# FFN 0 of a four-layer attention and FFN kernel: the order of GpSimd's and VectorE's work in a round, and where the weight preparation lies

### Which function is being tuned?

```python
x = x + L0_xattn(layernorm(x), ctx, ...)
x = x + L0_ffn(layernorm(x), ...)        # FFN 0: the stage that is changed
x = x + L1_xattn(...);  x = x + L1_ffn(...)   # FFN 1: 4-bit weights and inputs
x = x + L2_xattn(...);  x = x + L2_ffn(...)   # FFN 2: 8-bit weights and inputs
x = x + L3_xattn(...);  x = x + L3_ffn(...)   # FFN 3: ternary weights, 8-bit inputs

def L0_ffn(x, gate_w, wg, wu, wd, sg, su, sd):      # E = 8 experts of 64, top 2
    scores = softmax(x @ gate_w.T)
    weights, idx = top_k(scores, 2)
    cw = zeros(N, E).at[rows, idx].add(weights)
    h = silu(x @ wg) * (x @ wu)                     # all experts, 512 columns
    routed = einsum('ned,ne->nd', h @ wd, cw)
    shared = silu(x @ sg.T) * (x @ su.T) @ sd.T
    return routed + shared
```

### What was edited?

GpSimd's `deviations0(r+1)` stand right behind the power of round r, ahead of all four products. VectorE's order of a round goes from `less, hidden 0, stats4, hidden 1, hidden_shared, probabilities, hidden 2, weights, hidden 3, outputs` to `less, hidden 0, stats4, probabilities, hidden 1, weights, hidden_shared, hidden 2, hidden 3, outputs`, and then a part of the weight work: the scales in round 0, the 8-bit weight in round 1, the ternary ones (and `scales`) in round 2. `turn_weights`, `turned_weights`, `logits(0)` and `less(0)` move from behind attention 0 into `ffn0_head`, ahead of step 18; the semaphore `bf`, which releases `turn_weights`, is incremented at step 16.

```diff
@@ TensorE
             def ffn0_head(e, k, c):
                 if e == EARLY - 1:
+                    pe.wait_ge(loaded_later, 16 * n_later)
                     turn_inputs0(0)
+                    turn_weights()
+                    logits(0)
...
-                pe.wait_ge(loaded_later, 16 * n_later)
                 pe.wait_ge(S[0]["p"], 2 * B)
                 for r in range(B // GROUP + 1):
-                    if r < B // GROUP:
+                    if 0 < r < B // GROUP:
                         logits(r)
...
             pipeline(pe, attention_step(0), 3, early=ffn0_head)
-            turn_weights()
             ffn0(attention_step(1))
@@ ScalarE
                 else:
                     inputs_turned0(0)
+                    turned_weights()
...
-            turned_weights()
             ffn0(attention_step(1))
@@ GpSimd
                        route[r % 2][0], ALU.pow).then_inc(f["pw"], 1)
+                    if r + 1 < B // GROUP:
+                        deviations0(r + 1)
                     for j in range(GROUP):
-                        if j == 1 and r + 1 < B // GROUP:
-                            deviations0(r + 1)
                         if j == 0:
                             pool.wait_ge(f["wt"], r + 1)
@@ VectorE
+            def weights8():
+                quantize8(w2[:, :], w2_q[:, :], w_scale[:, 8:9], (w4_a, w4_b))
+
+            def ternary(src, dst, col):
+                ts(w4_a, src, w_scale[:, col:col + 1], RNE23, ALU.mult, ALU.add)
+                drain()
+                ts(w4_a, w4_a, RNE23, 1.0, ALU.subtract, ALU.min)
+                drain()
+                return ts(dst, w4_a, -1.0, None, ALU.max)
+
+            def weights_of_group(g):
+                drain()
+                if g == 0:
+                    weight_scales()
+                if g == 1:
+                    weights8()
+                if g == 2:
+                    ternary(w31, w31_q[:, :], 14)
                     drain()
+                    ternary(w32, w32_q[:, :, :].rearrange("p c n -> p (c n)"), 15).then_inc(prep["scales"], 1)
...
-                        if k in (3, 4, 5, 6, 7, B + 1):
+                        if k in (3, 4, 5, 6, 7, B):
                             drain()
+                        if k == B:
+                            dve.sem_inc(prep["bf"], 1)
...
-                        if k == B + 1:
-                            weight_scales()
-                            drain()
-                            weights_8_and_ternary()
...
             def ffn0_head(e, k, c):
                 if e == 0:
                     stats4(0, F[0], 1)
+                else:
+                    less(0)
...
                 for r in range(B // GROUP):
-                    less(r)
+                    if r:
+                        less(r)
                     hidden(r, 0)
                     if r + 1 < B // GROUP:
                         stats4(r + 1, f, 1)
+                    probabilities(r)
                     hidden(r, 1)
-                    hidden_shared(r)
-                    probabilities(r)
-                    hidden(r, 2)
                     drain()
                     weights(r)
+                    hidden_shared(r)
+                    hidden(r, 2)
                     hidden(r, 3)
                     if r:
                         outputs(r - 1)
+                    weights_of_group(r)
...
             pipeline(dve, attention_step(0), 3, early=ffn0_head)
-            drain()
-            dve.sem_inc(prep["bf"], 1)
             ffn0(attention_step(1))
```

More of the change, by code:

```diff
@@ L763, in turn_inputs0, with logits @@
                 last.then_inc(f["yT_ps"], 1)
+            def logits(g):
+                pe.wait_ge(F[0]["yT"], g + 1)
+                wait(pe, F[0]["hs"], g)
+                for j in range(GROUP):
+                    last = mm(bank[1][:, j * E0:(j + 1) * E0], xn_t[:, j, :], gs_w[:, 0:E0], start=True, stop=True)
+                last.then_inc(F[0]["s_ps"], 1)
             def ffn0_head(e, k, c):
                 if e == EARLY - 1:
+                    pe.wait_ge(loaded_later, 16 * n_later)
                     turn_inputs0(0)
+                    turn_weights()
+                    logits(0)
             def ffn0(early):
                 f = F[0]
[L772 to L777, removed]
                 def gate_up(g, j):
@@ L1663, in weights4_rescaled @@
                 tt(blocks(hq[:, g, :], NG), blocks(a_w4, NG), per_block(w_small[:, NG:2 * NG], NG), ALU.mult)
-            def weights_8_and_ternary():
-                work_a, work_b = w4_a, w4_b
-                quantize8(w2[:, :], w2_q[:, :], w_scale[:, 8:9], (work_a, work_b))
+            def weights8():
+                quantize8(w2[:, :], w2_q[:, :], w_scale[:, 8:9], (w4_a, w4_b))
+            def ternary(src, dst, col):
+                ts(w4_a, src, w_scale[:, col:col + 1], RNE23, ALU.mult, ALU.add)
                 drain()
-                for src, dst, col in ((w31, w31_q[:, :], 14),
-                                      (w32, w32_q[:, :, :].rearrange("p c n -> p (c n)"), 15)):
-                    ts(work_a, src, w_scale[:, col:col + 1], RNE23, ALU.mult, ALU.add)
-                    drain()
-                    ts(work_a, work_a, RNE23, 1.0, ALU.subtract, ALU.min)
-                    drain()
-                    last = ts(dst, work_a, -1.0, None, ALU.max)
-                    drain()
-                last.then_inc(prep["scales"], 1)
+                ts(w4_a, w4_a, RNE23, 1.0, ALU.subtract, ALU.min)
[9 more added lines that the diff above has]
+                    ternary(w31, w31_q[:, :], 14)
+                    drain()
+                    ternary(w32, w32_q[:, :, :].rearrange("p c n -> p (c n)"), 15).then_inc(prep["scales"], 1)
             def ln_stats(half, t, k):
@@ L1942, in ffn1, with each, less @@
                         rounded(i - 1, 1)
+            def each(ap):
+                return ap.rearrange("p (j o) -> p j o", o=1).to_broadcast([P, GROUP, E0])
+            def less(g):
+                psum = bank[1][:, 0:GROUP * E0].rearrange("p (j e) -> p j e", e=E0)
+                low = route[g % 2][8].rearrange("p j e -> p (j e)")[:, 0:GROUP]
+                dve.wait_ge(F[0]["s_ps"], g + 1)
+                reduce(low, psum, AX.X, ALU.max)
+                drain()
+                tt(route[g % 2][0], psum, each(low), ALU.subtract).then_inc(F[0]["e"], 1)
             def ffn0_head(e, k, c):
```

### What did one profiled run look like?

The page is one execution under the profiler, slowest core; times in us unless marked ns, Lnnn a source line. Parts: engine busy times, 40 slices in busy tenths (PEclk is TensorE's granted clock), DMA queues, the critical chain, the costliest instruction groups (busy, mean ns, idle before and its releaser), DMA issues.

```text
span 824.7 us, 18446 instructions
## 1 busy us (share of the span) xinstructions
PE 558.1 (68%) x5619; PEld 368.1 (45%) x5619; DVE 489.2 (59%) x1420; ACT 422.4 (51%) x1029; POOL 290.3 (35%) x543
## 2 busy tenths in 40 slices
PE   6799999657898788887312432799996138782352
PEld 4577777543455555554101211455563026551131
DVE  2778778423332257776788885467776853326763
ACT  3667877732323236665435764565563014445774
POOL 2445445405444423442024326344431023324410
PEclk9999999957888658999555555599999557996655
DMA  8733332200000124332000002133330014550001
GB/s 231 206 73 67 80 76 64 57 10 0 1 2 0 40 58 108 90 90 69 10 1 0 1 0 50 43 88 89 88 88 20 0 44 123 144 141 1 0 1 51
DMA packets 102631, 47.54 MB, mean 58 GB/s; under 512 B 82160, under 2 KB 92080, under 8 KB 102448
## 3 DMA queue, kind: packets, MB, share of 16 engines
q1 hardware_dynamic: 102576, 46.87, 22.7%
HBM read 26.92 MB, written 19.92 MB: 57 GB/s over the span
## 4 chain that ended last, share of the span: by engine, by line
issue 29%; PE 25%; DVE 15%; POOL 10%; ACT 6%; DVEq 5%; DMA 4%; POOLq 3%; SPq 1%; ACTq 0%
PE bank L514 3%; PE bank L448 3%; PE bank L555 2%; PE bank L463 2%; PE bank L809 2%; POOL tmp_a L1330 2%; POOL small L1449 2%; PE bank L480 2%; DMA scratch_q<-q_parts 1%; DMA stacks<-scratch_q 1%; PE bank L594 1%; DVE small L1537 1%; DVE mx L1720 1%; DVE xn L1696 1%; POOL tmp_b L1330 1%
## 5 line engine op out<-in xcount | busy, mean ns | idle before, releaser
L947 ACT ACTIVATE probs<-bank 128x512 f32<-128x512 f32 x160 | 91.0, 595 | 51.6 <-PE bank L484 45.2
L1720 DVE TENSOR_REDUCE mx<-bank 128x4 f32<-128x512 f32 x160 | 103.9, 684 | 18.7 <-PE bank L463 17.5
L1363 POOL CAST q_parts<-resid 128x128 bf16<-128x128 f32 x48 | 14.3, 298 | 97.3 <-DVE resid L1736 97.3
L514 PE MATMUL bank<-probs,v_slot 128*9 128x128 f32 x1024 | 45.3, 293 | 3.2 <-ACT probs L947 1.0
L1736 DVE SCALAR_TENSOR_TENSOR resid<-bank,w_bias_cols,q_parts 128x128 f32<-128x128 f32 x48 | 16.8, 350 | 50.8 <-ACT q_parts L997 50.8
L480 PE MATMUL bank<-stacks 48*128 48x128 bf16 x512 | 39.9, 230 | 3.1 <-DVE shift_t L1757 2.4
L550 PE MATMUL bank<-w_ident,xn 128*128 128x128 f32 x64 | 22.1, 345 | 28.6 <-DVE xn L1696 17.1
L484 PE MATMUL bank<-shift_t,pick_bf 64*128 64x128 bf16 x512 | 39.7, 229 | 0.0
L1020 ACT ACTIVATE att<-bank 128x512 f32<-128x512 f32 (+1 forms) x48 | 25.1, 524 | 22.3 <-PE bank L514 19.8
L1968 DVE TENSOR_TENSOR hid<-gated,bank 128x512 f32<-128x512 f32 x16 | 11.0, 686 | 42.3 <-PE bank L784 23.7
L1330 POOL TENSOR_TENSOR tmp_b<-tmp_b,rec 128x512 f32<-128x512 f32 x16 | 16.7, 1042 | 50.3 <-DVE rec L1776 50.3
(11 more groups left out here) (304 smaller groups left out, 1737.3 us busy)
## 6 DMA issues: line engine op xcount, KB each, us to landing
stacks<-scratch_k SPq DMA_DIRECT2D x64, 96.0 KB, 2.2
stacks<-scratch_q SPq DMA_DIRECT2D x64, 96.0 KB, 2.2
scratch_k<-k_parts SPq DMA_DIRECT2D x48, 96.0 KB, 1.8
scratch_q<-q_parts SPq DMA_DIRECT2D x48, 96.0 KB, 2.0
scratch_k<-k_parts SPq DMA_DIRECT2D x48, 64.0 KB, 1.7
scratch_q<-q_parts SPq DMA_DIRECT2D x48, 64.0 KB, 1.7
stacks<-scratch_k SPq DMA_DIRECT2D x16, 192.0 KB, 2.7
stacks<-scratch_q SPq DMA_DIRECT2D x16, 192.0 KB, 2.5
```

What stands on the lines that cost most here:

```text
L514: last = mm(bank[4][32 * j:32 * j + w, cols], v, probs[:, (s * U + u) % 4, j * T:(j + 1) * T], start=layer < 3, stop=True, skip_group_chec ...
L947: activation(probs[:, slot, :], bank[2 + u % 2][:, :], ACT.Tanh if layer == 3 else ACT.Exp, scale=float(d) ** -0.5).then_inc(sm["p"], 1)
L1720: top_ = reduce(mx[:, sM, at * UNIT:(at + 1) * UNIT], bank[u % 2][:, :].rearrange("p (h k) -> p h k", h=UNIT), AX.X, ALU.max)
```

### How fast was the old version?

| what | value |
|---|---|
| median of 3 runs | 825.36 us (821.94 to 828.78) |
| the profiled execution | 826.46 us |
| its span, first to last instruction | 824.7 us |
| busy: TensorE, VectorE, ScalarE, GpSimd | 558.1, 489.2, 422.4, 290.3 us |
| mean granted clock of TensorE | 0.777 of full speed |

### What happened to the run time?

Faster: a run takes 3.1% less time than it did.

The changed kernel takes 798.09 us (median of 4 runs, 796.41 to 800.06) against 826.82 (median of 4, 821.94 to 828.78): ratio 0.9687, 95% interval 0.9653 to 0.9722, so 3.1% faster. The forecast was 800 us in a range of 794 to 812. The profiled execution spans 794.6 us.

What follows compares the result with a forecast made beforehand. No engine was full over the span; FFN 0 was bound by TensorE, less stalls and a mean clock of 0.84 to 0.86. Savings of 10.3 + 10.2 + 4.8 = 25.3 us from 826.46 gave 801.2, as median 800 us, range 794 to 812.

Steps and rivals of the forecast that it cites:

- (1): End of FFN 0's rounds 0 to 2: TensorE's stalls before the transposes of inputs go wholly, 10.3 us.
- (2): FFN 0 rounds 1 to 3: TensorE's clock stays at 1.00 without the stalls, 10.2 us; bounds nothing to 10.2.
- The rival that the clock falls at the seam: Between FFN 0's rounds: small matmuls and the xn_t copy drop the clock anyway, 810 us; chance 0.10.
- a stall of 2.6 us is paid a second time: FFN 0: after such a stall, TensorE's clock is 0.50 for 6.39 us of gapless work.
- (3): VectorE in FFN 0's rounds: probabilities ahead of hidden(r,1) costs nothing, slack 3.4 us, and has no gain of its own.
- (4): Weight work, 7.4 us in one piece, spread over FFN 0's rounds on VectorE: cost 0, else up to 1 us.
- (5): Before FFN 0: turn_weights and logits(0) fill TensorE's 4.29 us wait, 4.8 us; bounds 0 and 6.3, if clock rises 1.5 earlier.
- The sum: Whole kernel: stalls 10.3, clock 10.2 and head 4.8 us make 25.3 us less.
- Slower: Attention 1: it loses the clock, 42 us more at 0.50 throughout, 842 us; chance 0.03.
- the blocking that the prediction expected: VectorE and GpSimd in FFN 0's rounds: shared SBUF port blocks whole instructions, at most about 1 us a round, inside slacks.

Runs made afterwards that it cites:

- e1: Kernel before with only GpSimd's deviations0(r+1) moved right behind the power: 804.38 us, ratio 0.9762.
- e9: Kernel before, nothing moved, with 6, 2 and 2 filler products on TensorE before its wait for xn in rounds 0 to 2: 811.76 us, ratio 0.9867.
- e6: Changed kernel with a useless power of 42 numbers (7.1 us) on GpSimd before the deviations in rounds 0 to 2: 804.07 us, ratio 0.9751.
- e2: Kernel before with only VectorE's new order of a round, no weight work in the rounds: 808.18 us, ratio 0.9818.
- e4: Changed kernel with the weight work in one piece again at step 17, ahead of sums(1): 797.46 us, ratio 0.9690.
- e3: Changed kernel with GpSimd's and VectorE's old orders put back, leaving the head and the spread weight work: 818.01 us, ratio 0.9933.
- e5: Changed kernel with a useless power of 32 numbers (5.4 us) on GpSimd before the deviations in rounds 0 to 2: 799.36 us, ratio 0.9705.
- e8: Changed kernel with the last quarter of FFN 0 reordered on TensorE and ScalarE, attention 1's first projections earlier: 787.36 us, ratio 0.9557.
- e7: Kernel before, nothing moved, with 10, 6 and 6 filler products on TensorE before its wait for xn in rounds 0 to 2: 822.74 us, ratio 0.9989.

### Why was the prediction right?

*(1) Deviations behind the power.* Right, 10.3 us: no idle time before any transpose of inputs, and e1 has the same rounds with this edit alone.

*(2) The clock.* Right, 10.2 us forecast for rounds 1 to 3, 9.9 measured there by e9 with all else left alone. The rival that the clock falls at the seam is out by rounds 1 to 3 of e1 and the changed kernel. The reading that a stall of 2.6 us is paid a second time was too low for e6, where it cost 2.6 and 5.1.

*(3) VectorE's order.* `hidden(3,1)` ended at 12.5 us after the logits' start (13.0 forecast) and `gate_up(3,3)` started at 14.1 (14.0). "No gain of its own" is right only behind (1). Alone, the order gives 1.8% (e2), because it brings `weight`, the product and the deviations behind it forward; the prediction had those rows and drew the consequence only for TensorE's transposes.

*(4) The spread work.* Cost 0, right (e4). It has no gain either, which the prediction had left with the head: (5) credited the move of the weight work with ending the 4.29 us wait. With `turn_weights` and the logits in that hole, e4 shows that the reciprocal may stay late.

*(5) The head.* 4.8 us forecast, 5.2 measured in the changed kernel, 5.0 in e3.

*The term that was off* is round 0, of which the sum had the stall alone: 5.02 us forecast, 7.5 measured (18.30 to 10.84), 2.4 more. About 0.5 of these lie behind the stall: the transposes and the wait for their copy took 1.80 us at half clock (202.05 to 203.85) and take 1.28 here (192.54 to 193.82). e9, which fills that stall, has 1.34 (203.65 to 204.99). The other 1.9 are nearly all the earlier rise of the clock, which the prediction had as a bound, 1.5 us in (5), and took nothing of: the first product at full speed starts 1.5 us into the round (184.47), in the kernel before 5.0. That product in the kernel before, and in e5, where TensorE's code is that of the changed kernel:

```profile
190.52 1.02 PE L784 MATMUL bank<-w_wu,xn_t 128*128 128x512 f32 x2
```

```profile
186.81 1.02 PE L788 MATMUL bank<-w_wu,xn_t 128*128 128x512 f32 x2
```

Part of it is luck of one profile. In e5 that product comes 4.5 us into the round (182.33 to 186.81), in e3, e4, e6 and e8, with the same head, 2.9 to 3.2 us; with the old head it is 3.2 us in e1 and 4.8 to 5.0 in e2, e7 and e9. So the new head seems to bring the rise forward, but by less than 3.5 us as a rule, and what sets the moment stays open. Round 0 is 11.4 to 12.1 us in e4, e5, e6 and e8, and 11.7 in e1 without the new head. The sum, 25.3, was 28.2 in its place: of the 2.9 us over it 2.4 are this round, 0.4 the head and 0.1 rounds 1 to 3.

*Slower.* Attention 1 did not lose its clock: from the last group's transposes on, the kernels with unchanged code there took 545.7 to 552.3 us.

### What carries over to other kernels?

Look up when the inputs of a late step were ready, not only what released it: here they lay ready for 10.3 us behind a product of the same engine that waited for a second engine, and either of two orders would have let them through, GpSimd's in all three rounds and VectorE's in two. Where a stall of TensorE stands in a dense stage at full clock, price the half-clock stretch behind it as well, from the same trace, and test it by keeping TensorE busy in the stall (a product of 512 columns is two instructions here, 0.86 us at full clock). After such a gain read the next seam in the same way: the same pattern one stage on was worth another 1.3%.

### What did the runs show of the hardware?

*Short idle times left the clock alone.* Idle times of 0.81 and 1.14 us left the clock at 1.00 (e5), 0.90 twice as well (e9); one of 2.59 us was followed by 10 us at 0.50 (e6), and with fillers in stalls of this size the clock stayed at 1.00 (e9).

*The shared port.* The COPY of 2 elements in round 0 took 0.88 us (193.59), and the small operation at 194.72 took 0.75; both end with one of GpSimd's four products, which run from 191.40 to 195.44. That is the blocking that the prediction expected, and it cost nothing, as VectorE had slack. But the multiply of `probabilities`, with both inputs outside PSUM, took its usual 0.19 us at 202.84, in the middle of GpSimd's power for the deviations (202.41 to 203.42). The Trainium skill, SBUF — State Buffer, section Who interferes with whom, would have it blocked until the end of that instruction; this trace doesn't show it, in any of three such places (also at 188.21 and 220.81).
